# Probabilities normalised before they are transposed, values as the stationary operand, new values copied by ScalarE

### What does this kernel compute?

```python
q = einsum('bsd,ed->bse', x, Wq).reshape(bsz, seqlen, HQ, D)   # HQ 32, HK 8, D 128; k and v likewise
q = _rope(_rmsnorm(q, q_norm_w), pos)                          # k too
kc = k_cache[block_table].reshape(bsz, L, HK, D)               # L = 512 cached keys a sequence
k_all, v_all = concatenate([kc, k], axis=1), concatenate([vc, v], axis=1)
scores = einsum('bqhd,bkhd->bhqk', q, repeat(k_all, 4, axis=2)) * SCALE
scores = where(valid[:, None, None, :], scores, -1e+30)
probs = softmax(scores, axis=-1)
o = einsum('bhqk,bkhd->bqhd', probs, repeat(v_all, 4, axis=2))
x = x + einsum('bse,de->bsd', o.reshape(bsz, seqlen, HQ * D), Wo)
x = x + _L1_cond_ref(...)   # a small mixing matrix chosen by each sequence
x = x + _L2_cond_ref(...)   # a linear layer whose weights are summed from 32 quantised deltas
x = x + _L3_cond_ref(...)   # a low-rank adapter
```

### What does the change do?

- Each pair's probabilities are divided by their sums on VectorE (a reciprocal of one column, then a multiplication of 128x544 in place), between the exponential and the transposes. The division of the outputs is gone.
- In the product with the values, the values are the stationary operand and the transposed probabilities move, so the outputs come out transposed. The eight transposes of the outputs in each round are gone; ScalarE and VectorE read the high and the low part straight from the bank of the product.
- That bank is free for the next four pairs only when the low part has been taken.
- The new values of four sequences are copied by ScalarE on their own partitions (four copies of 32x256) where they went by four DMAs; the last transposed block of a pair is placed so that the new keys fall on the matching rows.
- Some work moves: the values of the last pair but one go ahead of the last pair's transposes, the normalisation of the queries goes from step 6 to step 7, and some splits of weights to the end of the round.

```diff
# ScalarE
+            def keep_values(m):
                 act.wait_ge(s["v_sb"], m + 1)
                 act.wait_ge(s["pv_done"], m * PAIRS)
-                    act.dma_start(v_new[0:S, b, :], v_nat[S * b:S * (b + 1), :]).then_inc(s["vnew_in"], 16)
+                    ins = nc.scalar.copy(v_new[S * b:S * (b + 1), b, :], v_nat[S * b:S * (b + 1), :])
+                ins.then_inc(s["v_now_done"], 1)
...
-                    if i == 6:
+                    if i == HALF + 1:
                         take_outputs(n, 0)
...
             def take_outputs(n, half):
-                act.wait_ge(s["ot_psum"], 2 * n + (half + 1))
+                act.wait_ge(s["pv_done"], n * PAIRS + HALF * (half + 1))
                 nb = BT // 2
                 nc.scalar.copy(oT_hi[:, :, nb * half:nb * (half + 1), :].rearrange("p h b s -> p b h s"),
-                               bank(MB).rearrange("p (b h s) -> p b h s", b=nb, h=QH)).then_inc(s["ot_hi"], 1)
+                               bank(O).rearrange("p (b h s) -> p b h s", b=nb, h=QH)).then_inc(s["ot_hi"], 1)
# VectorE
             def round_(n, last=False, first=False, ahead=True, new=None, weights={}, output_weights={}):
                 for i in range(PAIRS + 2):
+                    if i == HALF + 2:
+                        low_outputs(n, 0)
+                    if 1 <= i <= PAIRS:
+                        divide(n, i - 1)
                     if 1 <= i < PAIRS:
                         masked(n, i)
...
-                    if i == 7:
-                        low_outputs(n, 0)
...
-                    if i == 5:
-                        outputs(n, 0)
-                    if i == 6 and not last:
+                    if i == 7 and not last:
                         normalise(n + 1)
...
+            def divide(n, j):
+                v.wait_ge(s["p_sb"], n * PAIRS + (j + 1))
+                nc.vector.reciprocal(inv[:, j:j + 1], sums[:, j:j + 1]).then_inc(s["inv_done"], 1)
+                v.wait_ge(s["inv_done"], n * PAIRS + (j + 1))
+                nc.vector.tensor_scalar(probs[:, j % 2, 0:KEYS], probs[:, j % 2, 0:KEYS], inv[:, j:j + 1], None, ALU.mult).then_inc(s["p_norm"], 1)
# TensorE
             def transpose_probs(n, j):
-                pe.wait_ge(s["p_sb"], n * PAIRS + (j + 1))
+                pe.wait_ge(s["p_norm"], n * PAIRS + (j + 1))
                 pe.wait_ge(s["pt_sb"], n * PAIRS + j)
                 for c in range(CH + 1):
-                    ins = nc.tensor.transpose(psum[:, 512 * PT + P * c:512 * PT + P * (c + 1)],
-                                              probs[:, j % 2, P * c:P * (c + 1)], ident[:])
+                    at = P * c if c < CH else L - S * (j // GH)
+                    ins = nc.tensor.transpose(psum[:, 512 * PT + P * c:512 * PT + P * (c + 1)], probs[:, j % 2, at:at + P], ident[:])
...
             def values(n, j):
...
                 if j % HALF == 0:
-                    pe.wait_ge(s["o_sb"], 2 * n + j // HALF)
+                    pe.wait_ge(s["ot_sb"], 2 * n + j // HALF)
...
-                    ins = mm(bank(O)[:, D * (j % HALF):D * (j % HALF + 1)], pT[:, j % 2, P * c:P * (c + 1)], vals,
-                             start=(c == 0), stop=(c == CH))
+                    ins = mm(out, vv[:, b, c, D * h:D * (h + 1)], pT[:, j % 2, P * c:P * (c + 1)], start=(c == 0), stop=False)
...
+                mm(out, v_new[:, b, D * h:D * (h + 1)], pT[:, j % 2, L:PCOLS],
+                   start=False, stop=True).then_inc(s["pv_done"], 1)
...
                     if i == PAIRS:
+                        values(n, PAIRS - 2)
                         transpose_probs(n, PAIRS - 1)
                         if not last:
                             queries(n + 1)
                             new_keys(n + 1, first)
...
-                    if i == 0 and not first:
-                        outputs(n - 1, 1)
-                    if i == 6:
-                        if not last:
-                            pe.wait_ge(s["raw_v"], n + 2)
-                        outputs(n, 0)
```

More of the change, by code:

```diff
@@ L55 @@
 HALVES = 2
-W_AT = ({1: (0, 1), 3: (2,), 7: (3,)}, {1: (4, 5)})
+SEAM = PAIRS + 2
+W_AT = ({1: (0, 1), 3: (2,), SEAM: (3,)}, {1: (4, 5)})
 KEYS_AT = {0: range(0, 6), 1: range(6, 11), 2: range(11, 16)}
-SEAM = PAIRS + 2
 WO_AT = {2: (0, 1), SEAM: (2, 3)}
-FIRST_WO_AT = {5: (0, 1), SEAM: (2, 3)}
+FIRST_WO_AT = {7: (0, 1), SEAM: (2, 3)}
 WAVES = TILES // WAVE
@@ L145, in build @@
         SC, PT, WO, O, MA, MB = 0, 2, 4, 5, 6, 7
-        names = """consts_in angle_params params_in mask_in big_in rows_ready tabs_in xt_in w_in w1_in w2_in wo_in vnew_in wq_loaded
+        names = """consts_in angle_params params_in mask_in big_in rows_ready tabs_in xt_in w_in w1_in w2_in wo_in v_now_done wq_loaded
             x_hi_done x_lo_done w_hi_done w_lo_done wo_hi_done wo_lo_done w_part0 w_part1 w_part2 wo_parts ropes_made ropes_out rope_in stream_in acc_in acc_out x1_in ot_hi
             pool_waits vector_waits sync_waits act_waits kv_in0 kv_in1 kv_in2 kv_in3 kv_used0 kv_used1 kv_used2 kv_used3 zeroed
-            rows_now_in0 rows_now_in1 rows_now_in2 rows_now_in3 kt_in0 kt_in1 kt_in2 kt_in3 pages_in mix_in rows_v angles
-            s_psum s_done p_sb pt_psum pt_sb pv_done o_sb ot_psum ot_sb
+            rows_now_in0 rows_now_in1 rows_now_in2 rows_now_in3 kt_in0 kt_in1 kt_in2 kt_in3 pages_in mix_in p_norm inv_done angles
+            s_psum s_done p_sb pt_psum pt_sb pv_done ot_sb
             qt_psum qt_sb_a qt_sb_v kn_psum kn_sb proj_psum raw_a raw_v v_sb crossed multiplied
@@ L299, in load_deltas @@
                 sp.dma_start(wq_in[:], t["wq"][bass.ds(m, 1)].rearrange("a p n -> (a p) n")).then_inc(s["wq_loaded"], 16)
[L301 to L306, removed]
             for b in range(2):
@@ L315, in _ @@
             sp.dma_start(t["stream"], t["x_nat"]).then_inc(s["stream_in"], 16)
-            sp.wait_ge(s["zeroed"], 2)
-            load_values(0)
             sp.wait_ge(s["w_lo_done"], 3 * HALVES)
@@ L331, in _ @@
             load_deltas(0)
-            load_round(2, 2, 0, 1, store=False, load=False, early=((load_output_weights, 0, 1),))
+            load_round(2, 2, 0, 1, store=False, load=False, first=((load_output_weights, 0, 1),))
             with sp.Fori(3, TILES - 1) as i:
@@ L485, in take_kv @@
                 if not first:
-                    act.wait_ge(s["vnew_in"], m * (16 * BT))
+                    act.wait_ge(s["v_now_done"], m)
                 nc.scalar.copy(v_nat[:], psum[:, 512 * MA + GH * D:512 * (MA + 1)]).then_inc(s["v_sb"], 1)
@@ L528, in pages_of @@
                     skip_runtime_bounds_check_because="the table holds pages of the cache")[1]
-            def load_values(m):
+            def keep_values(m):
                 act.wait_ge(s["v_sb"], m + 1)
                 act.wait_ge(s["pv_done"], m * PAIRS)
-                act.sem_inc(s["act_waits"], 1)
                 for b in range(BT):
-                    act.dma_start(v_new[0:S, b, :], v_nat[S * b:S * (b + 1), :]).then_inc(s["vnew_in"], 16)
+                    ins = nc.scalar.copy(v_new[S * b:S * (b + 1), b, :], v_nat[S * b:S * (b + 1), :])
+                ins.then_inc(s["v_now_done"], 1)
             def load_keys(kg, j, page):
@@ L587, in round_ @@
                     exponentials(n + 1, 0)
+                for piece in weights.get(SEAM, ()):
+                    act.wait_ge(s[f"w_part{piece // HALVES}"], 16 * new)
+                    split_weights(piece)
                 for piece in output_weights.get(SEAM, ()):
@@ L590, in round_ @@
                     split_output_weights(piece)
+                take_outputs(n, 1)
                 if not last:
-                    load_values(n + 1)
-                take_outputs(n, 1)
+                    keep_values(n + 1)
             def take_outputs(n, half):
-                act.wait_ge(s["ot_psum"], 2 * n + (half + 1))
+                act.wait_ge(s["pv_done"], n * PAIRS + HALF * (half + 1))
                 nb = BT // 2
                 nc.scalar.copy(oT_hi[:, :, nb * half:nb * (half + 1), :].rearrange("p h b s -> p b h s"),
-                               bank(MB).rearrange("p (b h s) -> p b h s", b=nb, h=QH)).then_inc(s["ot_hi"], 1)
+                               bank(O).rearrange("p (b h s) -> p b h s", b=nb, h=QH)).then_inc(s["ot_hi"], 1)
+            act.wait_ge(s["zeroed"], 2)
+            keep_values(0)
             exponentials(0, 0)
@@ L857, in round_ @@
                         delta_scales()
[L858 to L864, removed]
-                    if i == 7:
-                        low_outputs(n, 0)
-                    for piece in weights.get(i, ()):
-                        v.wait_ge(s["w_hi_done"], new * (3 * HALVES) + (piece + 1))
-                        split_weights(piece)
+                    if i == 1 and not first:
+                        v.wait_ge(s["dw_done"], n)
+                        take_delta(n)
                     for piece in output_weights.get(i, ()):
@@ L880, in round_ @@
```

(60 more changed lines are left out.)

### Where does the old version spend its time?

How to read it: one execution, slowest core, us unless ns; L and a number is a source line. 1 busy time by engine, 2 the same in 40 slices (tenths; PEclk the granted TensorE clock), 3 DMA queues, 4 the chain that set the end, 5 groups by cost and what they waited for, 6 DMA issues and landing times.

```text
span 1365.0 us, 31346 instructions
## 1 busy us (share of the span) xinstructions
PE 1291.4 (95%) x7602; PEld 1039.2 (76%) x7602; DVE 782.3 (57%) x1537; ACT 632.1 (46%) x1723; POOL 666.2 (49%) x718
## 2 busy tenths in 40 slices
PE   3879999998999999998999999998999999999898
PEld 2668888887887788887887878887788888888655
DVE  7656555556665555556666555656665555655422
ACT  4434554444464444444554444445555444454311
POOL 3454455555444545654445455554545655544500
PEclk9889999999999999999999999999999999999999
DMA  7865666686666666676766665566766655555511
GB/s 235 263 186 152 176 170 169 170 230 167 198 198 160 170 167 175 168 210 178 198 200 169 169 180 154 162 193 199 215 191 181 178 157 161 165 161 144 167 39 62
DMA packets 361775, 238.42 MB, mean 175 GB/s; under 512 B 309794, under 2 KB 314530, under 8 KB 356291
## 3 DMA queue, kind: packets, MB, share of 16 engines
q1 hardware_dynamic: 258336, 149.86, 37.9%
q0 software_dynamic: 24832, 67.27, 17.4%
q10 hardware_dynamic: 78530, 20.62, 6.6%
HBM read 220.79 MB, written 14.68 MB: 173 GB/s over the span
## 4 chain that ended last, share of the span: by engine, by line
PE 80%; DVE 5%; issue 5%; ACT 4%; ACTq 3%; DMA 1%; POOL 1%; DVEq 0%; SPq 0%; POOLq 0%
PE psum L1056 17%; PE psum L1071 15%; PE psum L1041 10%; PE psum L1006 6%; PE psum L1007 6%; PE psum L1008 6%; PE psum L1112 4%; PE psum L1113 4%; PE psum L1114 4%; PE psum L1073 2%; ACT probs_sb L546 2%; PE psum L1157 2%; ACTq L539 2%; PE psum L1124 2%; PE psum L1016 1%
## 5 line engine op out<-in xcount | busy, mean ns | idle before, releaser
L411 POOL DMA_INDIRECT vv_sb<-v,rows_now_sb x512 | 545.6, 1066 | 228.3 <-issue 123.7
L831 DVE CUSTOM_DVE_ANT_0 sc_sb<-psum,mask_sb 128x544 f32<-128x544 f32 x256 | 184.9, 722 | 319.0 <-PE psum L1073 298.0
L558 ACT COPY pT_sb<-psum 128x640 f32<-128x640 f32 x256 | 176.6, 690 | 300.0 <-PE psum L1041 161.9
L1056 PE MATMUL psum<-vv_sb,pT_sb 128*128 128x128 f32 x2048 | 278.2, 279 | 4.5 <-DVE o_nat_sb L923 4.5
L1071 PE MATMUL psum<-kT_sb,qT_sb 128*128 128x512 f32 x512 | 266.5, 603 | 15.7 <-DVE bias_sb L831 11.5
L1056 PEld LDWEIGHTS psum<-vv_sb,pT_sb 128*128 128x128 f32 x2048 | 250.9, 193 | 9.3 <-DVE o_nat_sb L923 8.0
L546 ACT ACTIVATE probs_sb<-sc_sb,bias_sb 128x544 f32<-128x544 f32 x256 | 192.8, 753 | 107.8 <-DVE bias_sb L831 107.8
L1041 PE MATMUL psum<-ident_sb,probs_sb 128*128 128x128 f32 x1280 | 192.6, 282 | 16.9 <-ACT probs_sb L546 16.9
L1073 PEld LDWEIGHTS psum<-kT_new_sb,qT_sb 128*128 128x128 f32 x512 | 98.4, 192 | 124.5 <-issue 124.5
L393 POOL TENSOR_SCALAR varr_sb<-ssq_sb 128x10 f32<-128x10 f32 x32 | 7.0, 218 | 366.2 <-ACT qrope_sb L500 366.0
L1006 PE MATMUL psum<-w_hi_sb,x_hi_sb 128*128 128x512 f32 x384 | 160.0, 417 | 14.5 <-DVE w_lo_sb L670 14.5
(11 more groups left out here) (128 smaller groups left out, 1728.1 us busy)
## 6 DMA issues: line engine op xcount, KB each, us to landing
kT_sb<-kT SPq DMA_DIRECT2D x1552, 32.0 KB
wq_in_sb<-wq SPq DMA_DIRECT2D x32, 1024.0 KB, 6.8
kT_sb<-kT ACTq DMA_DIRECT2D x496, 32.0 KB
x_in_sb<-xT SPq DMA_DIRECT2D x32, 256.0 KB
vv_sb<-v,rows_now_sb POOLq DMA_INDIRECT x512
acc_sb<-stream SPq DMA_DIRECT2D x32, 256.0 KB
stage_sb<-wo SPq DMA_DIRECT2D x8, 1024.0 KB, 6.7
stream<-acc_sb SPq DMA_DIRECT2D x32, 256.0 KB, 3.3
```

The source lines that it names most:

```text
L411: po.indirect_dma_start(out=vv[:, b, c, :], out_offset=None, in_=t["v"], in_offset=bass.IndirectOffsetOnAxis(ap=rows_now[:, b, c:c + 1], a ...
L558: nc.scalar.copy(pT[:, j % 2, :], psum[:, 512 * PT:512 * PT + PCOLS]).then_inc(s["pt_sb"], 1)
L831: nc.vector.tensor_tensor_reduce(out=sc[:, i % 2, :], in0=psum[:, 512 * SC:512 * SC + KEYS], in1=mask[:, i // GH % 2, :], scale=-SCALE, sc ...
L1056: ins = mm(bank(O)[:, D * (j % HALF):D * (j % HALF + 1)], pT[:, j % 2, P * c:P * (c + 1)], vals, start=(c == 0), stop=(c == CH))
```

### What were the times without the change?

| What | Value |
|---|---|
| Time, median of 3 runs | 1369.74 us (1366.66 to 1371.1) |
| The profiled execution's own time | 1366.81 us, span 1365.0 us |
| Busy: TensorE matmul / VectorE / ScalarE / GpSimd | 95% / 57% / 46% / 49% |
| Granted TensorE clock, mean | 0.989 |
| Chain of waits that ended last | TensorE 80%, VectorE 5%, issue 5%, ScalarE 4% |
| DMA | 238.42 MB, mean 175 GB/s |
| TensorE waits for the exponential, line 546 | 16.9 us in 35 waits |
| TensorE waits for the divided outputs, line 923 | 4.5 us and 1.9 us |

### What was predicted before the run?

TensorE, busy 95% of the span, was taken to set the time. New waits of 3.5 us against 1.2 us saved and 0.3 us of small waits gave about +2 us a round, +60 us in all: 1428 us, between 1380 and 1460.

### Faster or slower?

New time over old: 1.078, so slower.

The changed kernel takes 1475.7 us (median of 4 runs, 1472.31 to 1477.91) against 1368.4 us before: a ratio of 1.078, 95% interval 1.075 to 1.081, so 107 us slower.

What follows compares the result with a forecast made beforehand.

Steps and rivals of the forecast that it cites:

- about +2 us a round: Whole round: 3.5 us of new waits against 1.2 us saved and 0.3 us of small waits; +60 us in all.
- A division of about 0.75 us a pair: VectorE, between each exponential and its transposes: reciprocal 0.17 us and multiplication 0.51 us, with semaphores about 0.75 us a pair.
- Pair 4's transposes 0.9 us later: Pair 4's division stands behind an addition in VectorE's queue, moving its transposes from 667.07 to about 667.95, 0.9 us.
- Pair 5's 1.3 us later: Pair 5's division stands behind the outputs' low part (0.69 us), itself waiting for ScalarE's high part: about 1.3 us more.
- The loop of transposes, copy, exponential and division: Steps 5 to 8: 0.43 us slack, 0.75 us added, so 0.35 us over TensorE's work; 1.2 us a round with seam.
- The copies of the next queries: Last values placed ahead of the last transposes uncover these copies: estimated 0.6 us, while about 0.5 us of older wait goes.
- The four transposes of half a round's outputs: Leaving TensorE's queue: four take 0.59 us, a round's eight 1.2 us, and 32 rounds 38 us saved.
- The new waits: TensorE's added waits in a round, from the divisions, VectorE's order and the queries' copies: together 3.5 us.
- an older wait: At the last transposes of a round: placing the last values ahead of them removes about 0.5 us of waiting.
- Small waits: Waits that go with the dropped output transposes: 0.3 us a round saved.
- The rival, that the divisions hide and 1325 us are reached: Divisions hide behind TensorE's work, saved transposes and small waits remain, kernel ends near 1325 us; chance of faster 0.13.

### Why the prediction had the direction right and the size wrong

**Main cause.** The change puts a division by VectorE between each pair's exponential and its transposes, and TensorE, which sets the time, waits for it: 114.1 us in the changed kernel, where it waited 16.9 us for the exponential before. With the divided probabilities written to a tile that nobody reads, all of VectorE's work kept and only the wait gone, the kernel took 1361.5 us instead of 1475.7. With the division alone put in the kernel before, that kernel went from 1367.5 to 1510.4 us.

**Right: the direction and the ordinary round.** The forecast was about +2 us a round; an ordinary round went from 38.51 to 40.70 us. A round has eight pairs of sequence and key head, 0 to 7, one a step. The forecast's terms:

- A division of about 0.75 us a pair: 0.16 and 0.51 us, and 0.20 us from the start of the one to the start of the other.
- Pair 4's transposes 0.9 us later, behind an addition in VectorE's queue: the step grew from 2.70 to 3.52 us.
- Pair 5's 1.3 us later, behind the low part of the outputs: a wait of 1.27 us. With the low part one place behind the division the kernel took 1438.2 us, 37.5 us less. The Trainium skill has VectorE's queue as a strict FIFO ("TensorE: Matmul & The Clock Gate", its opening table of specifications). The trace agrees: VectorE stood idle for 0.81 us for ScalarE's high part, while the exponential that the next division needed had ended 0.5 us before the low part began.
- The loop of transposes, copy, exponential and division, put at 0.35 us more than TensorE's own work in a step that holds only pairs: the transposes of pairs 5 and 6 start 3.07 us apart, a plain step before took 2.70.
- The copies of the next queries, uncovered, were sized at 0.6 us; the wait is 0.9 us.

One term was read wrongly. The four transposes of half a round's outputs were put at 0.59 us, which is the length of a row, and the lengths of neighbouring rows overlap. In the kernel before, the next matmuls start 0.43 us after them:

```profile
671.65 0.60 PE L1124 MATMUL psum<-ident_sb,o_nat_sb 128*128 128x128 f32 x4
672.08 1.02 PE L1071 MATMUL psum<-kT_sb,qT_sb 128*128 128x512 f32 x2
```

So eight of them cost 0.86 us a round and not 1.2, and 28 us in all and not 38. The new waits were 3.3 us a round instead of 3.5: 0.8, 1.45, 0.37 and 0.22 us at the transposes of pairs 4 to 7 (the last against the kernel without a division) and 0.9 us for the copies, less an older wait of 0.46 us. Small waits of 0.2 us went (step 1 took 7.17 us instead of 7.38), where 0.3 were forecast. Waits and savings were both put too high, so the ordinary round came out close in part by luck.

**Wrong: the step from a round to the whole.** "About +2 us a round, +60 us in all" took every round for an ordinary one: 1428 us were forecast, at most 1460, and 1475.7 us measured. Ordinary rounds did give 31 x 2.19 = 68 us. Missing were 36 us, for which the forecast had no term:

- 25 us where a new group's weights come in. There VectorE has splits of weights, 1.22 us each, and an addition of 2.35 us that waits for a DMA, and the divisions stand behind them: TensorE waited 3.88 us in one step of such a round. Before, TensorE's longest wait in these rounds was 2.3 us, for a mask, and they took 16.8 us above ordinary ones; in the changed kernel they take 42.1 us, and with the wait for the division taken away 8.5 us. Five of the waits were followed by a lower granted clock, two before; at 1.8 us each (worked out below) that is an estimated 5 us of the 25.
- 11 us in the first two rounds. The diff also moves the first output weights and their load, so keys came late (waits of 5.9 and 2.9 us). With the old order of these rounds put back, these waits went, but TensorE waited up to 7.5 us for divisions behind the splits, and the kernel still took 1469.6 us. With the old order and no wait for divisions, the two rounds took 91.4 us, as before. The prediction did not price this part of the diff.

**The rival, that the divisions hide and 1325 us are reached, also had its gain too large.** Even with no division at all the kernel took 1351.2 us. Dropping the output transposes takes 0.86 us from a round, but without any division an ordinary round was only 0.43 us shorter than before, and 0.24 us with the division's work done and not waited for. Two new waits take the rest. With the last pair's values ahead of its transposes, nothing covers the copies of the next queries: TensorE waits about 0.85 us in 30 rounds, 26 us in all, where it waited 0.46 us for the last exponential before. And the products of the second half wait until VectorE has taken the low part from their bank. In the kernel without a division that step took 3.04 us, a plain one 2.70, and the loads of the values waited for the low part in 31 rounds:

```profile
PEld psum L1050 <- DVE oT_lo_sb L911: 9.8, 31, 0.3
```

### What carries over to other kernels?

Work put on a loop between engines (here transposes, copy, exponential, division) costs nothing only up to the slack of that loop in the tightest step; read that slack from the distance between two starts and the end of the last releaser, and the cost of what is dropped from starts too, not from the length of a row. An engine in program order adds whatever stands ahead of the new work in its queue, so price each kind of round apart: the ordinary one, those that exchange weights, and the first ones. And what leaves the engine that sets the time is a gain only if nothing else was hidden behind it.

### What did the runs show of the hardware that was not expected?

- **Waits of two to four microseconds lowered TensorE's granted clock, but not each time.** In the changed kernel, in which TensorE is 88% busy, after a wait of 3.88 us the granted clock was 0.59 over the next four microseconds, a mean of its two levels, 1.2 and 2.4 GHz. In the next round a wait of 2.89 us was followed by 0.57, and that step lasted 10.14 us instead of 5.46. So each of these two waits cost 1.8 us more than its own length. Eight rounds later the same step waited 2.89 us too, the clock stayed at 1.00, and the step lasted 8.53 us:

```profile
417.21 0.77 PE L1038 MATMUL psum<-ident_sb,probs_sb 128*128 128x128 f32 x5 [2.89 <-DVE probs_sb L923]
757.73 0.77 PE L1038 MATMUL psum<-ident_sb,probs_sb 128*128 128x128 f32 x5 [2.89 <-DVE probs_sb L923]
```

```profile
418.00:422.00 4.00, 4.00 (x17) 0.57 0.82 281
757.70:761.70 4.00, 3.97 (x25) 1.00 0.95 326
```

Of the eight waits above 2 us after the first two rounds, five were followed by a lower clock; those of 2.35, 2.89 and 3.33 us were not. What decides between them these runs do not show. The waits of up to 1.27 us in an ordinary round left the clock at 1.00.

- **A GpSimd copy of 128x4 took 1.38 us beside a VectorE operation.** The normalisation of the queries, now one step later, meets it:

```profile
684.33 1.49 DVE L785 TENSOR_TENSOR qrope_sb<-rotated_sb,rstd_sb 128x1280 f32<-128x1280 f32 x1
```

```profile
684.48 1.38 POOL L396 COPY rows_now_sb<-page_rows_sb 128x4 int32 x1
```

The median of these copies is 197 ns; this one ends 0.04 us after VectorE's operation, which reads two tiles in SBUF. The Trainium skill ("SBUF — State Buffer", the section on its two separate sides) says that VectorE and GpSimd lock a shared pair of ports for a whole instruction where VectorE has two SBUF inputs and GpSimd reads SBUF, and the trace agrees. TensorE had no wait for it.
